# Three list tiles of expert 0 placed inside the end of routing, and beta added to x1 by GpSimd

**Trace summary.** One profiled execution on the slowest core, in us unless ns is written; L12 is line 12 of the kernel. 1 busy time (PEld: TensorE's weight loads), 2 busy tenths in 40 slices (PEclk: granted clock), 3 DMA queues, 4 the chain that ended last, 5 costly groups with the idle time before them and its releaser, 6 DMA issues.

```text
span 831.1 us, 18388 instructions
## 1 busy us (share of the span) xinstructions
PE 708.2 (85%) x6366; PEld 546.0 (66%) x6366; DVE 537.1 (65%) x1273; ACT 351.0 (42%) x694; POOL 401.8 (48%) x489
## 2 busy tenths in 40 slices
PE   4996999999998995505998999999999999999800
PEld 3464565665656563404987899988899998889700
DVE  6883676868676777752758755557855555755557
ACT  4541646454545535122435333334533333433335
POOL 1253146455454547440555555555555555555523
PEclk9998999999999998756999999999999999999955
DMA  8214274544553424664535532325333333323478
GB/s 282 102 43 130 35 197 104 150 102 116 107 118 68 107 72 132 232 200 131 138 76 134 152 51 46 49 46 139 53 51 51 51 51 47 50 45 50 89 241 176
DMA packets 77595, 87.55 MB, mean 105 GB/s; under 512 B 16216, under 2 KB 68328, under 8 KB 77424
## 3 DMA queue, kind: packets, MB, share of 16 engines
q1 hardware_dynamic: 48672, 46.58, 19.8%
q0 software_dynamic: 18288, 25.18, 18.0%
q10 hardware_dynamic: 10592, 15.25, 5.4%
HBM read 54.11 MB, written 37.07 MB: 110 GB/s over the span
## 4 chain that ended last, share of the span: by engine, by line
PE 54%; DVE 14%; issue 9%; DMA 8%; ACT 7%; POOL 5%; DVEq 0%; POOLq 0%; SPq 0%; ACTq 0%
PE bank L292 16%; PE bank L293 16%; PE bank L294 16%; DMA moe_sum<-y_w,idcur 3%; DMA front_pool<-in_x 2%; DVE r_sb L1026 2%; PE bank L1766 2%; POOL x L524 1%; ACT xn L728 1%; PE bank L1509 1%; DVE sq L953 1%; DMA xm<-expert_lists 1%; POOL expert_lists L544 1%; POOL h2x L564 1%; ACT front_pool L672 1%
## 5 line engine op out<-in xcount | busy, mean ns | idle before, releaser
L882 ACT ACTIVATE r_sb<-bank,b1c 128x256 f32<-128x256 f32 x288 | 119.7, 473 | 239.1 <-PE bank L294 233.8
L638 POOL DMA_INDIRECT moe_sum<-y_w,idcur x72 | 118.0, 1639 | 168.0 <-DVE y_w L1400 147.0
L292 PE MATMUL bank<-xmT,weight_pool 128*128 128x256 f16 x400 | 110.2, 276 | 1.6 <-DVE xmT L1372 1.6
L293 PE MATMUL bank<-xmT,weight_pool 128*128 128x256 f16 x400 | 110.1, 275 | 0.0
L294 PE MATMUL bank<-xmT,weight_pool 128*128 128x256 f16 x400 | 110.1, 275 | 0.0
L292 PE MATMUL bank<-weight_pool,rT 128*128 128x256 f16 x400 | 109.1, 273 | 0.5 <-DVE rT L1389 0.5
L293 PE MATMUL bank<-weight_pool,rT 128*128 128x256 f16 x400 | 109.0, 273 | 0.0
L294 PE MATMUL bank<-weight_pool,rT 128*128 128x256 f16 x400 | 109.0, 273 | 0.0
L1389 DVE TENSOR_TENSOR rT<-r_sb,rT 128x512 f16<-128x512 f32 x144 | 100.8, 700 | 5.0
L1387 DVE CAST rT<-r_sb 128x512 f16<-128x512 f32 x144 | 65.3, 453 | 58.5 <-ACT r_sb L882 55.3
L1400 DVE SCALAR_TENSOR_TENSOR y_w<-bank,wcur,b2w 128x256 f32<-128x256 f32 x72 | 31.4, 477 | 94.0 <-PE bank L294 86.2
(11 more groups left out here) (262 smaller groups left out, 1779.7 us busy)
## 6 DMA issues: line engine op xcount, KB each, us to landing
xm<-expert_lists SPq DMA_DIRECT2D x37, 256.0 KB, 3.0
front_pool<-in_x SPq DMA_DIRECT2D x16, 512.0 KB, 3.9
out_x<-modulation_rows SPq DMA_DIRECT2D x8, 512.0 KB, 10.9
mixer_w<-in_W1T ACTq DMA_DIRECT2D x4, 1024.0 KB, 5.3
mixer_w<-in_W2T ACTq DMA_DIRECT2D x4, 1024.0 KB, 9.4
out_x<-x POOLq DMA_DIRECT2D x7, 512.0 KB, 5.8
moe_sum<-h2x SPq DMA_DIRECT2D x7, 512.0 KB, 4.4
weight_pool<-in_W1T ACTq DMA_DIRECT2D x3, 1024.0 KB, 5.0
```

The source lines that it names most:

```text
L292: pe.matmul(ps, sh, mh, start=first, stop=False)
L293: pe.matmul(ps, sh, ml, start=False, stop=False)
L638: pool.indirect_dma_start(out=moe_acc, out_offset=bass.IndirectOffsetOnAxis(ap=idcur[:, j:j + 1], axis=0), in_=y_w[:, j, :], in_offset=Non ...
L882: act.activation(hf[:, c, :], bank[c // 2][:, (c % 2) * T:(c % 2 + 1) * T], ACT.Relu, bias=b1c[:, e * KF + c:e * KF + c + 1], scale=1 / WS)\
```

**Timings so far.**

| | before |
|---|---|
| time, median of 3 runs | 831.39 us (831.0 to 835.28) |
| profiled execution, its own time | 832.78 us |
| its span | 831.1 us |
| TensorE busy in matmuls (PE) | 708.2 us, 85% of the span |
| VectorE (DVE) | 537.1 us, 65% |
| GpSimd (POOL) | 401.8 us, 48% |
| ScalarE (ACT) | 351.0 us, 42% |
| chain that ended last | PE 54%, DVE 14%, issue 9%, DMA 8%, ACT 7%, POOL 5% |
| indirect additions to `moe_sum` | 72, two for each list tile |

**Computes.**

```python
h = _layernorm(x, axis=-1) * (1 + ca) + sa
x = x + ga * _L0_attn_ref(h, ...)            # projection, conv, gate, inner layer norm, two products
h = _layernorm(x, axis=-1) * (1 + cb) + sb
x = x + gb * _L0_ffn_ref(h, ...)

# _L0_ffn_ref
logits = jnp.einsum('bsd,ed->bse', tgt, Wr) + br
top_v, top_i = jax.lax.top_k(logits, 2)
top_w = jax.nn.softmax(top_v, axis=-1)
...
h = jnp.einsum('bsd,efd->bsef', tgt, W1) + b1
h = jax.nn.relu(h)
o = jnp.einsum('bsef,edf->bsed', h, W2) + b2
tgt2 = jnp.einsum('bsed,bse->bsd', o, router_w)
return _layer_norm(tgt + tgt2, gamma, beta)
```

**Patch.** Two things are done. First, rows 0 to 511 of the list of expert 0 are loaded behind the scatter of block 4, and 256 more rows, beginning where the list stood then (at most row 512), behind that of block 5. These three early tiles are put through the two layers between the steps that route blocks 6 and 7; the list loop starts expert 0 at a row computed at run time (`row0`). The tile products, their weights and their addition become functions that both places call. Some PSUM banks and one SBUF buffer (`hm`) change, and the weights of experts 2 and 3 are requested later in ScalarE's order. Second, the copies of beta into the output go away: GpSimd adds a row of beta to x1 in SBUF and stores the sum with a plain DMA.

```diff
+    EARLY = 3
...
-        xm = sb("xm", [P, TS, D])
+        xm_all = sb("xm", [P, EARLY, TS, D])
+        xm = xm_all[:, 0, :, :]
...
-        hm = rT[:, :, :, :].rearrange("p h k (a t) -> p h (k a) t", t=T)
-        meta = sb("meta", [P, TS, PAYLOAD])
+        hm = sq[:, :, :].rearrange("p k n -> p (k n)").bitcast(F16).rearrange("p (h k t) -> p h k t", h=2, k=KF)
+        meta_all = sb("meta", [P, EARLY, TS, PAYLOAD])
...
-        OUT_BANK_LAST = (0, 1, 2, 0)
+        OUT_BANK_LAST = (0, 1, 2, 3)
+        def route_bank(b):
+            return bank[7] if isinstance(b, int) and b >= NB - 2 else bank[3]
...
# SyncE
+            def load_early(n, row):
+                rows = gathered[bass.ds(row, T), :]
+                sp.dma_start(xm_all[:, n, :, :], rows[:, 0:D].rearrange("(p j) c -> p j c", j=TS))\
+                  .then_inc(EARLY_LOADED[n], 16)
+                sp.dma_start(meta_all[:, n, :, :],
+                             rows[:, C_ID:C_ID + PAYLOAD].rearrange("(p j) c -> p j c", j=TS))\
+                  .then_inc(EARLY_LOADED[n], 16)
             def body(i, front, mid, route, pre, pre2):
-                if front:
-                    sp.dma_start(block_rows(out_rows, i), beta_row(i)).then_inc(S["beta_stored"], 16)
...
+                    sp.wait_ge(S["xb_done"], (i - 1) * SUB)
+                    sp.dma_start(be_row[:, :], mod_bc(i - 1, 3, 4)).then_inc(S["be_loaded"], 16)
...
+                if isinstance(i, int) and i == NB - 1:
+                    sp.wait_ge(S["scattered"], (NB - 3) * (32 * SUB))
+                    for n in range(EARLY - 1):
+                        load_early(n, n * T)
...
+            sp.wait_ge(S["scattered"], (NB - 2) * (32 * SUB))
+            sp.wait_ge(S["row0_step"], 2)
+            load_early(EARLY - 1, sp.value_load(tab_row2[0:1, 0:1], min_val=0, max_val=(EARLY - 1) * T))
...
-                    row = nc.s_assert_within(e * REGION + t * T, 0, NE * REGION - T)
+                    row = nc.s_assert_within(e * REGION + row0 + t * T, 0, NE * REGION - T)
...
# GpSimd
-            def add_x1(b):
-                wait_alone(pool, S["x1_done"], (b + 1) * SUB)
-                wait_alone(pool, S["beta_stored"], (b + 1) * 16)
-                pool.dma_start(rows_of(out_rows, b), x1[:, :, :], accum_op=ALU.add).then_inc(S["x1_stored"], 16)
+            def store_x1(b):
+                wait_alone(pool, S["be_loaded"], (b + 1) * 16)
+                wait_alone(pool, S["x1_done"], (b + 1) * SUB)
+                for j in range(SUB):
+                    pool.tensor_tensor(tmp[:, j, :], x1[:, j, :], be_row[:, :], ALU.add).then_inc(S["xb_done"], 1)
+                wait_alone(pool, S["xb_done"], (b + 1) * SUB)
+                pool.dma_start(rows_of(out_rows, b), tmp[:, :, :]).then_inc(S["x1_stored"], 16)
             def body(i, front, mid, route, pre, pre2):
                 if route:
                     b = i - 2
-                    add_x1(b)
...
                     scatter(i - 2, h2x)
+                if mid:
+                    store_x1(i - 1)
...
             run(pool, body)
-            add_x1(NB - 2)
+            pool.wait_ge(S["row_stored"], 16 * (NB - 2))
             h2_rows(NB - 2, h2x_last)
+            early_weights(0)
+            rows_free(0)
             payload(NB - 2, h2x_last)
             scatter(NB - 2, h2x_last)
+            early_add(0)
+            early_weights(1)
             payload(NB - 1, h2x)
             scatter(NB - 1, h2x)
+            rows_free(1)
+            early_add(1)
+            early_weights(2)
+            rows_free(2)
+            early_add(2)
...
# ScalarE, after the loop
             s_hi(NB - 1)
+            for c in range(KF):
+                hidden(0, 0, c)
             w_next(1)
-            w_next(2)
             h2T_hi(NB - 2)
             router_tanh(NB - 2)
             xn2_norm(NB - 1, 0)
             xn2_norm(NB - 1, 1)
             h2T_hi(NB - 1)
+            xmT_hi(1)
             router_tanh(NB - 1)
+            for c in range(KF):
+                hidden(0, 1, c)
+            xmT_hi(2)
             w_split(1)
+            w_next(2)
+            for c in range(KF):
+                hidden(0, 2, c)
             w_next(3)
...
# VectorE, output projection of a block
                     if not (isinstance(b, int) and b == 0):
-                        dve.wait_ge(S["x1_done"], b * SUB)
+                        dve.wait_ge(S["x1_stored"], b * 16)
...
# VectorE, after the loop
             s_lo(b, 0)
             s_lo(b, 1)
+            for q in range(KF // 2):
+                hidden(0, q)
...
             h2T_lo(b - 1)
...
             h2_last(b)
+            weighted_rows(0)
             h2T_lo(b)
             top2(b)
+            xmT_lo(1)
             slots(b)
+            for q in range(KF // 2):
+                hidden(1, q)
+            xmT_lo(2)
...
+            do2(dve.tensor_tensor(cnt[:, 0:1], cnt[:, 0:1], row0_f[:, :], ALU.subtract))
...
+            w_split(1, range(WQ // 2))
+            weighted_rows(1)
+            for q in range(KF // 2):
+                hidden(2, q)
+            w_split(1, range(WQ // 2, WQ))
+            xmT_lo(EARLY)
+            weighted_rows(2)
...
# TensorE, last stage
+                if isinstance(i, int) and i == NB - 1:
+                    pe.wait_ge(S["r_done"], NB * KI)
+                    turn_m(0)
...
# TensorE, after the loop
             spread_rstd(NB - 1)
+            wait_alone(pe, S["w_ready"], WQ)
+            layer1(0, 0)
             turn_h2(NB - 2)
             out_proj(NB - 1, 0, False)
             logits(NB - 2)
...
             ranks(NB - 2)
             out_proj(NB - 1, 3, False)
+            layer2(0, 0)
             turn_h2(NB - 1)
             logits(NB - 1)
+            turn_m(1)
             ranks(NB - 1)
-            turn_m(0)
+            pe.wait_ge(S["t_done"], NB * SUB)
+            layer1(0, 1)
+            turn_m(2)
+            layer2(0, 1)
+            layer1(0, 2)
+            layer2(0, 2)
+            pe.wait_ge(S["tables_ready"], 1)
+            turn_m(EARLY)
```

More of the change, by code:

```diff
@@ L56, in adaln_kernel @@
     MAXT = 48
-    assert 2 * TOKENS // T + NE < MAXT and KF * T == SUB * INNER
+    EARLY = 3
+    assert EARLY + 2 * TOKENS // T + NE < MAXT - 2 and KF * T == SUB * INNER
     C_ID, C_W, C_WD, C_FIRST, RW = D, D + 1, D + 2, D + 3, D + 8
@@ L250, in adaln_kernel @@
         W_LOADED = [sem("w_loaded_even"), sem("w_loaded_odd")]
+        EARLY_LOADED = [sem(f"early_loaded_{n}") for n in range(EARLY)]
         FIN_LOADED = [sem(f"fin_loaded_{b}") for b in range(NB)]
@@ L371, in _ @@
                          filler[:, :, 0:D]).then_inc(S["acc_filled"], 16)
+            for n in range(EARLY):
+                sp.dma_start(gathered[n * T:(n + 1) * T, :].rearrange("(p j) c -> p j c", j=TS),
+                             filler[:, :, :]).then_inc(S["early_filled"], 16)
+            sp.nop().then_inc(S["xm_loaded"], 16 * EARLY)
+            sp.nop().then_inc(S["meta_loaded"], 16 * EARLY)
+            def load_early(n, row):
[5 more added lines that the diff above has]
+                  .then_inc(EARLY_LOADED[n], 16)
             def body(i, front, mid, route, pre, pre2):
-                if front:
-                    sp.dma_start(block_rows(out_rows, i), beta_row(i)).then_inc(S["beta_stored"], 16)
                 if mid and not (isinstance(i, int) and i == 1):
@@ L540, in scatter @@
             def scatter(b, rows):
+                if isinstance(b, int) and b == 0:
+                    pool.wait_ge(S["early_filled"], 16 * EARLY)
+                if isinstance(b, int) and b == NB - 3:
+                    for n in range(EARLY - 1):
+                        pool.wait_ge(EARLY_LOADED[n], 32)
+                if isinstance(b, int) and b == NB - 2:
+                    pool.wait_ge(EARLY_LOADED[EARLY - 1], 32)
                 wait_alone(pool, S["slots_done"], b + 1)
@@ L596, in _, with tile_weights @@
             run(pool, body)
-            add_x1(NB - 2)
+            def tile_weights(e, g, rows):
+                wait_alone(pool, S["yw_done"], g * TS + 1)
+                pool.tensor_scalar(w_first[:, :], rows[:, :, C_FIRST - D], float(NE - e), None, ALU.is_equal)\
+                    .then_inc(S["meta_step"], 1)
+                pool.wait_ge(S["meta_step"], g * 2 + 1)
+                pool.tensor_tensor(w_first[:, :], w_first[:, :], rows[:, :, C_WD - D], ALU.mult)\
+                    .then_inc(S["meta_step"], 1)
+                pool.wait_ge(S["meta_step"], g * 2 + 2)
+                pool.tensor_tensor(wcur[:, :], w_first[:, :], rows[:, :, C_W - D], ALU.add)\
+                    .then_inc(S["wcur_done"], 1)
+                pool.wait_ge(S["wcur_done"], g + 1)
+                pool.tensor_tensor(b2w[:, :, :], b2r[:, e:e + 1, :].to_broadcast([P, TS, D]),
+                                   wcur[:, :].unsqueeze(2).to_broadcast([P, TS, D]), ALU.mult)\
+                    .then_inc(S["b2w_done"], 1)
@@ new lines, in rows_free, with tile_add @@
```

(188 more changed lines are left out.)

83 lines of the change are left out of this document (28 added, 55 removed).

**Outcome.** Faster: a run takes 4.0% less time than it did.

The kernel after takes 799.33 us (median of 4 runs, 798.02 to 799.83), against 831.75 us (831.0 to 835.28) for the kernel before beside it: a ratio of 0.9603, 95% interval 0.9583 to 0.9623, so 32.4 us less. The span of its profiled execution is 798.1 us, 33.0 less than the 831.1 of before.

What follows compares the result with a forecast made beforehand. Routing's end was taken as a chain of short steps leaving TensorE idle, after which TensorE sets the pace; 831.4 - 32.8 - 2 + 2.9 + 2 = 801.5, plus 1 for waits: 802.5 us, range 795 to 813.

Steps and rivals of the forecast that it cites:

- three tiles of 10.92 us: End of routing: three tiles of expert 0 move into TensorE's idle stretch, taking 32.8 us off the path.
- 2 us for entering the list loop at full clock: Start of the list loop: TensorE no longer enters at the low clock, so another 2 us go.
- 2.9 us for the adds of beta: Before routing of block 6: GpSimd adds beta to four x1 tiles ahead of the store, 4 x 0.73 us onto the path.
- 2 us for delays of routing: Routing: early products precede its steps in order on TensorE, VectorE and ScalarE; most fits into waits, 2 us estimated delay.
- 1 us for waits: Between early tiles: 1 us added to the sum for waits.
- That the early products end about when the last rows land: After ranking: two early tiles (21.8 us) run while GpSimd scatters and the last rows travel, ending roughly when those arrive.
- That moving beta changes nothing in the loop of the mixer: Mixer loop: the adds come after the scatter, where GpSimd idled over 4 us, so nothing was expected there.
- The strongest case for slower: Adds and x1 store hold up output projection in seven stages (20 us), routing delayed 18 us: 834.6 us; slower overall 0.04.
- a 37th tile: List loop: milder slower case, an extra tile because the early list is cut at an odd row, 813 us; no separate chance.

**Why the forecast of 802.5 us held, and which of its terms did not.**

**The main cause: early list tiles in a hole of TensorE.** In the kernel before, TensorE was busy 6.26 us of 340 to 360 us and not at all from 360 to 380 us, since the end of routing is a chain of short steps elsewhere. The three tiles of expert 0 were put there. With the early tiles alone (beta still copied by DMA) the kernel took 809.5 us against 832.4, 22.9 us less. In the traces, the stretch from the last row-scale step (TensorE spreads the row scale of the inner layer norm once in each stage of the mixer) to the turn, or transposition, of the fourth tile of expert 0 shrank from 89.4 to 62.4 us, 27.0 of the 33.0 us between the two spans.

**The size of that term.** The forecast took off three tiles of 10.92 us and 2 us for entering the list loop at full clock, 34.8 us, and put on 2.9 us for the adds of beta, 2 us for delays of routing and 1 us for waits: 28.9 us net. Measured from the row-scale step of a late stage (near 245 us), where the kernel after was 8.1 us ahead, to the turn of the fourth tile, it gained 24.9 us. The three tiles took 32.0 us in the kernel before (381.68 to 413.68). The list loop began at 380.75 us, which is 7.1 us late once the lead of 8.1 us is allowed for, where 5.9 us had been put on. The 2 us for the clock do not show in the total: the clock did rise (granted 0.50 from 380 to 385 us before, 1.00 after), but the stretch from the turn of the first list tile to the next took 10.2 us before and 9.6 us after, since TensorE waited 1.4 us for the next rows. In the chain of waits these were requested only at 384.79 us, behind a small request that stood until 382.6 us for GpSimd's work on an early tile. From the fourth tile of expert 0 to the end both kernels took 417.4 us.

**That the early products end about when the last rows land** was right: rows requested at 376.5 us landed at about 380.0, and the list loop's first turn followed the last early product at 380.75. With two early tiles instead of three the kernel took 813.5 us, 14 us more than with three: TensorE then stood idle for 14.0 us and began the list loop at a granted clock of 0.50. The loop even began 2.6 us later, since its rows took 7.2 us to load in place of 3.5, next to a transfer of weights that this edit had moved; with a load of 3.5 us it would have begun about 1 us earlier than with three tiles (an estimate). So the third tile was hidden but for about 1 us.

**That moving beta changes nothing in the loop of the mixer was the step that failed.** It was read from one steady stage, where GpSimd had 4 us to spare, and rightly for that stage: from the row-scale step near 95 us to that near 245 us the kernel gained only 0.8 us more. What was missed lies before it. At the start two copies of beta of 512 KB each stood in SyncE's queue ahead of the load of a block of x, and a third was issued right behind it; that load took 11.9 us, VectorE's work stood in order behind it, and TensorE waited 7.6 us. Without the copies the load takes 3.7 us, and the kernel is 7.3 us ahead by 92 us. With all copies kept, but two of them issued only when the load had landed, the load took 8.1 us, the wait 3.8 us, and the kernel 825.05 us against 832.4 (median of five, 823.93 to 829.4; the traced execution was 3.9 us ahead): the order of the transfers is the cause, not the bytes. How much of it is due to the copy issued right behind the load was not measured by itself. The Trainium skill, on the page "DMA: Bandwidth & Descriptors", section "Queues, rings and completion order", says that on each DMA engine the descriptors of one queue are consumed in ring order; the times agree, as the load took 3.7, 8.1, 11.9 and 14.7 us with no copy, one copy, two copies, and two copies with three fills of 264 KB ahead of it in SyncE's queue.

**The adds of beta cost about what was forecast, and slow down VectorE besides.** The forecast had four adds of 0.73 us, 2.9 us, delay the rows that GpSimd makes for routing. In the kernel after GpSimd was 5.8 us ahead where the adds begin and 2.5 us ahead behind them and their store, so they cost it 3.3 us. With beta alone moved to GpSimd the same stretch cost 3.3 us too, and the kernel took 828.0 us against 832.4; its lead was 7.9 us at the start and 3.8 at the first list tile, so 4.1 us were given back. Not forecast was that steps of VectorE on 4 or 12 columns take about 0.65 us beside the adds in place of 0.16: the lead of the kernel after at the row-scale step fell from 8.1 to 7.0 and 5.9 us in the last two stages. In the last one the kernel before has three such slow steps too, so that only about 0.5 us of that stage's 1.1 us is shown to come from them.

The total came out 3.2 us below the forecast, and that it is so close is in part luck: 8.1 us gained in the mixer were not forecast, and the other terms fell 4.0 us short. Left open: the two halves alone gain 4.4 and 22.9 us, together 27.3, and the whole change 32.4. Some of it is visible: with the copies kept, the early tiles' own fill transfers lengthen the wait at the start to 10.4 us. But repeated executions of each half spread over 4 to 6 us, so the rest of the difference was not settled. The strongest case for slower, that the store of x1 holds up each stage, did not occur: a loop stage took 37.2 us before and 37.1 us after. Neither did a 37th tile: both kernels make 72 additions to `moe_sum`, two for each of 36 tiles.

**What to carry to other kernels.**

Where a chain of short steps leaves the main engine idle, look for work whose inputs are complete earlier and that can be cut to a fixed size; count how much fits by when the last input of the next phase lands, and do not stop short of it, since the last piece also keeps the clock up. Price a change in every phase in which its instructions run, the first stages too: a steady stage with slack says nothing about the start, where transfers in one queue stand behind each other. When a slow transfer stands in the chain, look at what was issued ahead of it on the same queue before its own size.

**What the runs showed of the hardware.**

Short steps of VectorE take turns with GpSimd's additions: a step on 128 x 4 values took 0.16 us alone and 0.64 to 0.65 us while GpSimd added tiles of 128 x 256 (four adds in 2.76 us), about one step for each add, in the kernel after and likewise with beta alone. The kernel before has it too, with steps of 0.57 and 0.58 us beside one addition for routing. The Trainium skill, on the page "SBUF — State Buffer", section "Who interferes with whom", says that a VectorE instruction with two SBUF inputs contends with a GpSimd instruction that reads SBUF, and that the port pair which the two share is an exclusive lock; these times agree for such steps, as each grew by 0.5 us, most of one add (0.69 us).
